# Layer norm of batches 1 and 2 moved to ScalarE, and the experts' first row tiles loaded one step earlier, in a fused attention and mixture-of-experts kernel

## The chip, the core and the metric

The kernel runs on one core of a Trainium2 chip. The metric is the time of one execution on the device in microseconds (us), as a median of several runs. TensorE is the matmul engine, VectorE (DVE), ScalarE (ACT) and GpSimd (POOL) are the other compute engines, and SyncE (SP) is used here only to issue DMAs.

## The reference

The input x has 8 batches of 512 rows of 128 numbers. Each row is layer-normalized; attention and a mixture of experts both read the normalized rows, and both results are added to x:

```python
xn = _layernorm(x, axis=-1)
x = x + _L0_attn_ref(xn, W_Q, W_K, W_V, W_O) + _L0_ffn_ref(xn, Wg, W1, W2, W3)
```

Attention has 16 heads of 8 dimensions with rotary positions on queries and keys. The router softmaxes 8 logits per row and takes the two best experts; an expert is `W2 (silu(W1 x) * (W3 x))` with 352 hidden units, and the two results are added with weights normalized to a sum of 1. Everything is float32.

## The kernel before

Each engine runs its own hand-written list of work, and semaphores order the engines among each other. The list is laid out as a pipeline of steps: `pipeline` calls `step(b, s)` for the batches b = -2 to 8, with 16 steps s for each. Steps of b = -2 and -1 fill the pipeline, those of b = 0 to 7 are the attention of batch b, one group of 4 heads by 128 keys in each step. Ahead of the attention of a group, the maximum of every query row is found: TensorE computes all scores once (line 597), VectorE reduces them with their sign turned (line 990), GpSimd splits the maxima into three bfloat16 terms (lines 1255 to 1258), TensorE turns them (line 498), ScalarE copies them into `mrow` (line 726), and the queue on SP moves them as rows into the stack of queries `q_st` (line 419, four DMAs). Then the score matmul (line 584) subtracts them by itself, and ScalarE's exponential (line 753) follows.

A batch's rows are normalized two batches ahead of its attention. `layer_norm(b)` on VectorE treats batch b + 2: statistics (lines 877 to 901, with a square root on ScalarE, line 803), then four instructions (line 926), one for each 128 rows, that subtract the mean and multiply by `rstd` into `xn`. It is called at step (-2, 0) for batch 0, at (-2, 6) for batch 1 and at (-1, 14) for batch 2; for batches 3 to 5 one of the four instructions stands in each of the steps 6 to 9. TensorE transposes `xn` (use "xnT", line 517), and GpSimd keeps a copy of it for the experts (line 1274). Batches 6 and 7 are normalized early for the router, on ScalarE in `center_late_rows`: a pass that adds the negated mean (line 791) and a pass that multiplies by `rstd` (line 797).

In the fill, VectorE multiplies the projections of batch 0 by cosine and sine (line 973) and splits the results (lines 936 to 940); the queue writes them to memory and loads the stacks (lines 351 and 371); the turned pairs of batch 1 (line 360) go to GpSimd, which splits that batch (lines 1285 to 1289). At (-1, 12) to (-1, 15) TensorE also computes the router's logits of the late rows (line 546), and ScalarE copies them (line 779); the first score matmul at (0, 0) waits for this copy and for the first group's rows of maxima.

GpSimd sends every token's row to its two experts' slots in memory with 64 indirect DMAs (line 1312, semaphore `second_sent` for the second half). After step (7, 5), `EXPERTS_AT`, every engine runs its part of `experts`: 71 tiles of 128 slots. For each tile the queue loads the rows (line 467), TensorE transposes them (line 668), VectorE copies the result (line 1156), TensorE multiplies by the gate and up weights (line 673, 2 x 3 matmuls), ScalarE copies those weights of the tile's expert two tiles ahead (line 830) and applies Silu (line 844), VectorE takes the product (line 1169), and TensorE does the down projection (line 685). There are four tile buffers `xt`. The queue's part of `experts` is

```python
wait(sp, second_sent, 16 * TILES)
def tile(j, d):
    if not peeled(j, d, 4):
        wait(sp, xT_copied, d + (j - 3))
    sp.dma_start(xt[j % 4][:], ...)
```

so the first four loads (`peeled`) wait only for the last send, but they stand on the queue behind what step (7, 5) issues, the four DMAs of line 419. TensorE's first transposition of the experts waits, besides its load, for every use of the shared bank up to this step, the last of which is ScalarE's copy into `mrow`.

Of the kernel before, what the change touches and what calls it, by code (L numbers as in the profile page):

```python
# [27 lines left out]
ALU = mybir.AluOpType  # L28
# [3 lines left out]
P = 128  # L32
B, L, D = 8, 512, 128
# [94 lines left out]
def block_kernel(nc, x, w_q, w_k, w_v, w_o, w_g, w1, w2, w3, cos_t, sin_t, ones_rows, out):  # L128
    with ExitStack() as ctx:
# [27 lines left out]
        stats = sb("stats", [P, TILES, 6])  # L157
        mv = sb("mv", [P, TILES, 2])
        var, root, rstd = sb("var", [P, TILES]), sb("root", [P, TILES]), sb("rstd", [P, TILES])
        neg_mean, idle = sb("neg_mean", [P, LATE * NT]), sb("idle", [P, 1])  # L160
        xn = sb("xn", [P, NT, D])
        xnT = sb("xnT", [P, L])
# [77 lines left out]
        q_written, k_written, stacks_loaded = sem("q_written"), sem("k_written"), sem("stacks_loaded")  # L240
        rows_kept, first_pairs = sem("rows_kept"), sem("first_pairs")
        q_turned, k_turned = sem("q_turned"), sem("k_turned")
        means_known, late_centered = sem("means_known"), sem("late_centered")
        late_made, late_turned, late_copied, late_logits, logits_kept = (
            sem("late_made"), sem("late_turned"), sem("late_copied"), sem("late_logits"), sem("logits_kept"))
# [82 lines left out]
        def _(sp):  # L328
# [59 lines left out]
            def step(b, s, d):  # L388

                if s == 0 and -1 <= b < B - 1 and b != 0:  # L390
                    write_parts(b + 1, d)
                if s == 2 and -1 <= b < B - 1 and b != 0:
                    load_stacks(b + 1, d)
                if (b, s) == (-1, 14):
                    write_parts(1, 0)
                if (b, s) == (0, 2):
                    load_stacks(1, 0)
                if (b, s) == (-1, 3) or s == 7 and 0 <= b < B - 2:
                    turn_pairs(0, b + 2)
                if (b, s) == (-1, 3) or s == 11 and 0 <= b < B - 2:  # L400
                    turn_pairs(1, b + 2)
                if s == 7 and 0 <= b + 1 < E:
                    load_expert(b + 1, d)
                if s == 6 and 0 <= b < 4:

                    wait(sp, consts, CONSTANTS)
                    quarter = SLOT_TILES // 4
                    for i in range(0, quarter, BLANKS):
                        first = at((quarter * b + i) * P, quarter * P, d)
                        sp.dma_start(slots[bass.ds(first, BLANKS * P)].rearrange("(t p) n -> p t n", p=P),  # L410
                                     blank[:]).then_inc(slots_blank, 16)
                for u in USES:
                    if u[0] == s and u[2] == "maxT" and active(b, u):
                        grp, n = GROUPS * b + u[3], use_no(b, "maxT", u[3], d)
                        wait(sp, misc_emptied, n + 1)
                        pb = (b + u[3] // GROUPS) % 2
                        for j in range(G):
                            first = HALF * (j % 2) + ROWS
                            sp.dma_start(q_st[pb][first:first + MTERMS, 2 * (u[3] % GROUPS) + j // 2, :],
                                         mrow[MTERMS * j:MTERMS * (j + 1), :]).then_inc(max_rows, 16)  # L420

                if (b, s) == (B - 1, RESULTS_AT[0]):
                    load_results(range(0, 1))
                if (b, s) == (B - 1, RESULTS_AT[1]):
                    load_results(range(1, 2))
                if (b, s) == (B - 1, 9):
                    load_results(range(2, 4))
                if (b, s) == (B - 1, 12):
                    store_batches()
# [21 lines left out]
            def store_batches():  # L451

                for c in range(B - 1):
# [3 lines left out]
                        sp.wait_ge(combined, DVE_COMBINES.index(c) + 1)  # L457
                    sp.dma_start(out_dram[c], x_sb[:, NT * c:NT * (c + 1), :]).then_inc(stored, 16)

            def experts():  # L460
                wait(sp, second_sent, 16 * TILES)

                def tile(j, d):

                    if not peeled(j, d, 4):
                        wait(sp, xT_copied, d + (j - 3))
                    sp.dma_start(xt[j % 4][:], slots[bass.ds((d + j) * P, P), :]).then_inc(
                        xt_loaded[j % 4], 16)

                expert_loop(sp, tile)  # L470

# [243 lines left out]
        def _(act):  # L715
# [26 lines left out]
            def step(b, s, d):  # L742
                live = 0 <= b < B
                if (b, s) == (-2, 0):
                    deviations(0)

                def exps(j0, j1):
                    for j in range(j0, j1):
                        n = 4 * (STEPS * b + s) + j
                        if j % 4 == 0 and n >= 8:  # L750
                            act.wait_ge(pv_done, at(n // 4 - 1, STEPS, d))
                        act.wait_ge(scores_made, at(n + 1, 4 * STEPS, d))
                        nc.scalar.activation(probs[:, n % 8, :], score_bank(b, s, j), ACT.Exp,  # L753
                                             scale=float(HD) ** -0.5).then_inc(probs_made, 1)

                n = STEPS * b + s - 1
                if n >= NT and n % NT == 0 and n // NT <= GROUPS * B:
                    copy_context(n // NT - 1, b, d)
                if live:
                    exps(0, 1)  # L760
                for u in uses(b, s - 1, "B"):
                    shared(b, u, d)
                if live:
                    exps(1, 4)
                for u in uses(b, s, "A"):
                    shared(b, u, d)
                if (b, s) == (-2, 7):
                    deviations(1)
                if (b, s) == (-1, 7):
                    deviations(2)  # L770
                    center_late_rows()
                    deviations(3)
                    nc.scalar.activation(idle[:], idle[:], ACT.Exp)
                if (b, s) == (-1, 8):
                    act.wait_ge(late_turned, 1)
                    nc.scalar.copy(probs[:, 0:LATE, :], ps_s[:, 0:LATE, :]).then_inc(late_copied, 1)
                if (b, s) == (-1, 15):
                    act.wait_ge(late_logits, 1)
                    nc.scalar.copy(logits[:, :, NT * (B - LATE):], ps_s[:, 0, 0:LATE * NT * E].rearrange(
                        "p (t e) -> p e t", e=E)).then_inc(logits_kept, 1)  # L780
                if (b, s) == (ROUTE, 6):

                    act.wait_ge(r_shift, 1)
                    nc.scalar.activation(r_e[:], r_s[:], ACT.Exp).then_inc(r_exp, 1)

            def center_late_rows():

# [70 lines left out]
        def _(dve):  # L858
# [54 lines left out]
            def layer_norm(b, d, tiles=range(NT)):  # L913
# [4 lines left out]
                if b == -1:  # L918
                    dve.wait_ge(x_second, 16 * 2)
                    statistics(1)  # L920
                if b + 2 >= 1 and 0 in tiles:
                    dve.wait_ge(misc_filled, use_no(b - 1, "xnT", 2, d) + 1)
                    dve.wait_ge(rows_kept, at(b + 2, 1, d))
# [455 lines left out]
```

## Time and profile before

| what | us |
|---|---|
| median of 3 runs | 626.87 |
| the runs | 627.27, 622.89, 626.87 |
| the profiled execution | 624.26 |
| its span, first to last instruction | 622.3 |

The profile is of one execution. Times in its rows are counted from the start of the span. A row of a timeline or of the chain names start, length, engine, line and tile, and a count of merged instructions; behind it may stand how long the engine was idle before and what ended that. PE is TensorE, PEclk is the clock granted to TensorE as a share of 2.4 GHz (0.50 is 1.2 GHz), SPq is the queue on SyncE. Matmuls are pipelined, so their rows overlap.

### The profile page before, as it was taken

How to read it: one execution, taken by the hardware profiler on the slowest of the kernel's cores; microseconds unless marked ns; L12 is line 12 of the kernel's file. 1: busy time of each engine (PE TensorE's matmuls, PEld its weight loads, DVE VectorE, ACT ScalarE, POOL GpSimd, SP SyncE). 2: the span in 40 equal slices, each digit the busy share in tenths (PEclk: the TensorE clock that was granted, in tenths of full speed). 3: DMA queues.
4: the chain of work that ended last, by engine and by line, in shares of the span. 5: the costliest groups of instructions: out<-in, count | busy, mean ns of one | idle time of the engine just before them, and what ended most of it. 6: DMA issues, size and time to landing. Idle time of an engine off the chain costs nothing.

```text
span 622.3 us, 14512 instructions
## 1 busy us (share of the span) xinstructions
PE 559.3 (90%) x4931; PEld 298.2 (48%) x4932; DVE 480.7 (77%) x872; ACT 418.4 (67%) x792; POOL 251.5 (40%) x400
## 2 busy tenths in 40 slices
PE   4468999999999998999999999996999999999984
PEld 2223333333333332232333333334999999999522
DVE  6987899799799789999988999984445454544585
ACT  1323878777787775578777888885566666656692
POOL 4234035025106203312775787760344444444330
PEclk9755999999999999799999999998999999999997
DMA  6564554762671672352175258111222222222384
GB/s 193 142 129 104 105 131 99 124 131 64 136 150 25 153 140 56 80 123 62 36 179 113 70 142 180 51 45 26 57 64 60 64 63 63 64 63 57 89 205 140
DMA packets 66733, 61.88 MB, mean 99 GB/s; under 512 B 7996, under 2 KB 60732, under 8 KB 65324
## 3 DMA queue, kind: packets, MB, share of 16 engines
q1 hardware_dynamic: 62360, 52.30, 37.0%
q0 software_dynamic: 4320, 8.89, 4.9%
q8 instruction: 32, 0.52, 0.4%
q14 instruction: 21, 0.17, 0.1%
HBM read 28.78 MB, written 28.32 MB: 92 GB/s over the span
## 4 chain that ended last, share of the span: by engine, by line
PE 62%; DVE 14%; ACT 13%; issue 5%; DMA 3%; SPq 2%; POOL 1%; ACTq 0%; POOLq 0%; DVEq 0%
PE ps L673 15%; PE ps L584 13%; PE ps L619 12%; ACT probs L753 10%; PE ps L685 8%; DVE negm L990 6%; PE ps L503 2%; PE ps L597 2%; PE ps L527 2%; PE ps L531 2%; DVE x_sb L1142 1%; PE ps L510 1%; PE ps L668 1%; ACT ctx_sb L809 1%; PE ps L498 1%
## 5 line engine op out<-in xcount | busy, mean ns | idle before, releaser
L753 ACT ACTIVATE probs<-ps 128x512 f32<-128x512 f32 x512 | 280.3, 598 | 86.6 <-PE ps L584 80.4
L990 DVE TENSOR_REDUCE negm<-ps 128x2 f32<-128x1024 f32 x256 | 307.1, 1221 | 33.2 <-PE ps L597 26.0
L597 PE MATMUL ps<-k_st,q_st 48*128 48x512 bf16 x512 | 171.4, 405 | 11.6 <-DVE negm L990 11.6
L584 PE MATMUL ps<-q_st,k_st 51*128 51x512 bf16 x512 | 173.9, 390 | 5.4 <-ACT probs L753 0.7
L619 PE MATMUL ps<-probs,v_st 128*32 128x256 f32 x2048 | 165.1, 394 | 9.5 <-ACT ctx_sb L809 4.3
L673 PE MATMUL ps<-xn,probs 128*118 128x128 f32 x852 | 107.2, 276 | 0.0
L1335 POOL DMA_INDIRECT results<-v_stage,y_to x71 | 68.1, 959 | 96.5 <-DVE v_stage L1162 94.2
L673 PEld LDWEIGHTS ps<-xn,probs 128*118 128x118 f32 x852 | 100.9, 186 | 0.0
L584 PEld LDWEIGHTS ps<-q_st,k_st 51*128 51x128 bf16 x512 | 40.3, 93 | 124.9 <-ACT probs L753 90.1
L1169 DVE TENSOR_TENSOR parts<-rest,ps 118x384 f32<-118x384 f32 x71 | 39.4, 555 | 77.9 <-PE ps L673 70.0
L619 PEld LDWEIGHTS ps<-probs,v_st 128*32 128x32 f32 x2048 | 41.2, 108 | 90.0 <-issue 82.5
L1312 POOL DMA_INDIRECT slots<-rows,slot x64 | 62.2, 972 | 20.8 <-issue 15.1
L1255 POOL CAST msplit<-negm 128x16 bf16<-128x16 f32 x32 | 6.8, 214 | 153.3 <-DVE negm L990 153.3
L830 ACT COPY probs<-w_sb 128x704 f32 x71 | 55.2, 779 | 19.2 <-PE ps L673 18.6
L844 ACT ACTIVATE rest<-ps 118x384 f32<-118x384 f32 x71 | 34.9, 491 | 44.8 <-PE ps L673 44.8
L685 PE MATMUL ps<-w_sb,parts 117*128 (+1 forms) x426 | 59.2, 275 | 0.6 <-DVE v_stage L1162 0.6
L685 PEld LDWEIGHTS ps<-w_sb,parts 117*128 117x128 f32 (+1 forms) x426 | 53.1, 191 | 0.8 <-issue 0.8
L597 PEld LDWEIGHTS ps<-k_st,q_st 48*128 48x128 bf16 x512 | 39.0, 94 | 19.1 <-DVE negm L990 17.1
L1285 POOL TENSOR_TENSOR rope_a<-rope_a,rest 128x512 f32<-128x512 f32 x14 | 17.8, 1270 | 45.4 <-DMA rest<-rope_b 41.8
L726 ACT COPY mrow<-ps 12x512 bf16<-12x512 bf16 x32 | 17.9, 559 | 11.3 <-PE ps L498 11.3
L668 PE MATMUL ps<-ident,xt 128*128 128x128 f32 x71 | 19.9, 280 | 5.9 <-DMA xt<-slots 5.4
L503 PE MATMUL ps<-ident,ctx_sb 128*128 128x128 f32 x128 | 21.0, 286 | 0.8 <-ACT ctx_sb L809 0.8
(154 smaller groups left out, 459.5 us busy)
## 6 DMA issues: line engine op xcount, KB each, us to landing
terms<-parts SPq DMA_DIRECT2D x32, 192.0 KB
q_st<-terms SPq DMA_DIRECT2D x14, 384.0 KB, 5.6
k_st<-terms SPq DMA_DIRECT2D x14, 384.0 KB, 9.2
slots<-blank SPq DMA_DIRECT2D x12, 387.0 KB, 5.9
xt<-slots SPq DMA_DIRECT2D x71, 64.5 KB, 1.8
terms<-parts SPq DMA_DIRECT2D x32, 128.0 KB
rest<-rope_b SPq DMA_DIRECT2D x56, 64.0 KB, 2.0
w_sb<-in_w SPq DMA_DIRECT2D x16, 176.0 KB
```

The source lines that it names most:

```text
L584: nc.tensor.matmul(score_bank(b, s, j), k_st[par][own, h // 2, kb * P:(kb + 1) * P], q_st[par][own, h // 2, :], start=True, stop=True).the ...
L597: last = nc.tensor.matmul(ps_m[:, 2 * half + hh, :], q_st[mb][own, 2 * mg + pr, qb * P:(qb + 1) * P], k_st[mb][own, 2 * mg + pr, :], start ...
L619: last = nc.tensor.matmul(ps_ctx[32 * j:32 * j + 32, cols], v_st[pb][:, pk, G * pg + j, :], probs[:, 4 * (ps_ % 2) + j, cols], start=(pk = ...
L673: last = nc.tensor.matmul(ps[0:WIDE, 2 * (j % 2) + k, c * P:(c + 1) * P], w_now[j % 2][:, HID * k + c * STRIDE:HID * k + c * STRIDE + WIDE ...
L685: last = nc.tensor.matmul(ps[:, 5, 0:D], hidT[j % 2][0:m, c * P:(c + 1) * P], w2_sb[0:m, bass.ds(e, 1), c, :].rearrange("p a n -> p (a n)" ...
L753: nc.scalar.activation(probs[:, n % 8, :], score_bank(b, s, j), ACT.Exp, scale=float(HD) ** -0.5).then_inc(probs_made, 1)
L830: nc.scalar.copy(w_now[j % 2].rearrange("p (k n) -> p k n", k=2), w13_sb[:, bass.ds(e, 1), :, :].rearrange("p a k n -> p (a k) n")).then_i ...
L844: nc.scalar.activation(gate[j % 2][0:WIDE], ps[0:WIDE, 2 * (j % 2), 0:CHUNKS * P], ACT.Silu).then_inc(gate_made, 1)
L990: nc.vector.tensor_reduce(negm[:, g % 2, qb, 2 * pr:2 * pr + 2], ps_m[:, 2 * half:2 * half + 2, :], axis=AX.X, op=ALU.max, negate=True).th ...
L1169: nc.vector.tensor_tensor(hidT[j % 2][0:WIDE], gate[j % 2][0:WIDE], ps[0:WIDE, 2 * (j % 2) + 1, 0:CHUNKS * P], ALU.mult).then_inc(hid_made, 1)
L1312: nc.gpsimd.indirect_dma_start(out=slots, out_offset=bass.IndirectOffsetOnAxis(ap=slot[:, k, t:t + 1], axis=0), in_=rows[:, t, :], in_offs ...
L1335: nc.gpsimd.indirect_dma_start(out=results, out_offset=bass.IndirectOffsetOnAxis(ap=y_to[j % UNROLL][:], axis=0), in_=y_sb[j % 4], in_offs ...
```

## The change

The normalization of batches 1 and 2 leaves VectorE. In its place VectorE writes the negated means of the batch into `own_mean` and returns. ScalarE gets `normalize(c)`: a pass of four instructions that adds the negated mean, and one of four that multiplies by `rstd`, called at step (-2, 7) for batch 1 and at (-1, 14) for batch 2. The waits for the transposes and for GpSimd's copy of the former `xn` move with it. The queue issues the loads of the experts' first four row tiles at step (7, 4), behind the wait for the last send, and no longer in `experts`.

```diff
--- before.py
+++ after.py
@@ -157,6 +157,7 @@
         stats = sb("stats", [P, TILES, 6])
         mv = sb("mv", [P, TILES, 2])
         var, root, rstd = sb("var", [P, TILES]), sb("root", [P, TILES]), sb("rstd", [P, TILES])
+        own_mean = sb("own_mean", [P, 2 * NT])
         neg_mean, idle = sb("neg_mean", [P, LATE * NT]), sb("idle", [P, 1])
         xn = sb("xn", [P, NT, D])
         xnT = sb("xnT", [P, L])
@@ -240,6 +241,7 @@
         q_written, k_written, stacks_loaded = sem("q_written"), sem("k_written"), sem("stacks_loaded")
         rows_kept, first_pairs = sem("rows_kept"), sem("first_pairs")
         q_turned, k_turned = sem("q_turned"), sem("k_turned")
+        own_means, own_centered = sem("own_means"), sem("own_centered")
         means_known, late_centered = sem("means_known"), sem("late_centered")
         late_made, late_turned, late_copied, late_logits, logits_kept = (
             sem("late_made"), sem("late_turned"), sem("late_copied"), sem("late_logits"), sem("logits_kept"))
@@ -419,6 +421,10 @@
                             sp.dma_start(q_st[pb][first:first + MTERMS, 2 * (u[3] % GROUPS) + j // 2, :],
                                          mrow[MTERMS * j:MTERMS * (j + 1), :]).then_inc(max_rows, 16)
 
+                if (b, s) == (B - 1, EXPERTS_AT - 1):
+                    sp.wait_ge(second_sent, 16 * TILES)
+                    for j in range(4):
+                        load_rows(j, 0)
                 if (b, s) == (B - 1, RESULTS_AT[0]):
                     load_results(range(0, 1))
                 if (b, s) == (B - 1, RESULTS_AT[1]):
@@ -457,15 +463,16 @@
                         sp.wait_ge(combined, DVE_COMBINES.index(c) + 1)
                     sp.dma_start(out_dram[c], x_sb[:, NT * c:NT * (c + 1), :]).then_inc(stored, 16)
 
+            def load_rows(j, d):
+                sp.dma_start(xt[j % 4][:], slots[bass.ds((d + j) * P, P), :]).then_inc(xt_loaded[j % 4], 16)
+
             def experts():
-                wait(sp, second_sent, 16 * TILES)
 
                 def tile(j, d):
 
                     if not peeled(j, d, 4):
                         wait(sp, xT_copied, d + (j - 3))
-                    sp.dma_start(xt[j % 4][:], slots[bass.ds((d + j) * P, P), :]).then_inc(
-                        xt_loaded[j % 4], 16)
+                        load_rows(j, d)
 
                 expert_loop(sp, tile)
 
@@ -766,6 +773,9 @@
                     shared(b, u, d)
                 if (b, s) == (-2, 7):
                     deviations(1)
+                    normalize(1)
+                if (b, s) == (-1, 14):
+                    normalize(2)
                 if (b, s) == (-1, 7):
                     deviations(2)
                     center_late_rows()
@@ -783,6 +793,23 @@
                     act.wait_ge(r_shift, 1)
                     nc.scalar.activation(r_e[:], r_s[:], ACT.Exp).then_inc(r_exp, 1)
 
+            def normalize(c):
+
+                act.wait_ge(own_means, c)
+                act.wait_ge(stat_seq, 3 * 2)
+                act.wait_ge(misc_filled, ORDER[(c - 3, "xnT", 2)] + 1)
+                act.wait_ge(rows_kept, c)
+                for t in range(NT):
+                    i = NT * (c - 1) + t
+                    last = nc.scalar.activation(xn[:, t, :], x_sb[:, NT * c + t, :], ACT.Identity,
+                                                bias=own_mean[:, i:i + 1])
+                last.then_inc(own_centered, 1)
+                act.wait_ge(own_centered, c)
+                for t in range(NT):
+                    last = nc.scalar.activation(xn[:, t, :], xn[:, t, :], ACT.Copy,
+                                                scale=rstd[:, NT * c + t:NT * c + t + 1])
+                last.then_inc(xn_made, 1)
+
             def center_late_rows():
 
                 first = TILES - LATE * NT
@@ -918,6 +945,10 @@
                 if b == -1:
                     dve.wait_ge(x_second, 16 * 2)
                     statistics(1)
+                if b < 1 and b != -2:
+                    nc.vector.tensor_scalar(own_mean[:, NT * (b + 1):NT * (b + 2)], mv[:, NT * (b + 2):NT * (b + 3), 0],
+                                            -1.0, None, ALU.mult).then_inc(own_means, 1)
+                    return
                 if b + 2 >= 1 and 0 in tiles:
                     dve.wait_ge(misc_filled, use_no(b - 1, "xnT", 2, d) + 1)
                     dve.wait_ge(rows_kept, at(b + 2, 1, d))
```

VectorE in the fill, from the end of batch 1's statistics to the rotary products of batch 0 (`rope_a` and `rope_b`). Before:

```order
20 L895 TENSOR_TENSOR rstd<-var,rstd 128x8
21 L897 TENSOR_TENSOR root<-rstd,root 128x8
22 L899 TENSOR_SCALAR root<-root 128x8
23 L901 RECIPROCAL rstd<-root 128x8
24 L926 TENSOR_SCALAR xn<-x_sb,mv,rstd 128x128 x4
25 L973 TENSOR_TENSOR rope_a<-ps,cos_sb 128x512
26 L973 TENSOR_TENSOR rope_b<-ps,sin_sb 128x512
```

With the change, the same place:

```order
20 L922 TENSOR_TENSOR rstd<-var,rstd 128x8
21 L924 TENSOR_TENSOR root<-rstd,root 128x8
22 L926 TENSOR_SCALAR root<-root 128x8
23 L928 RECIPROCAL rstd<-root 128x8
24 L949 TENSOR_SCALAR own_mean<-mv 128x4
25 L1004 TENSOR_TENSOR rope_a<-ps,cos_sb 128x512
26 L1004 TENSOR_TENSOR rope_b<-ps,sin_sb 128x512
```

The four instructions of 128 columns are gone, and one of 4 columns stands there. The same exchange is made among the reductions at step (-1, 14).

ScalarE at the end of the fill: the copy of the first maxima rows (`mrow`), the copy of the late rows' logits, and the first exponentials (`probs<-ps`). Before:

```order
21 L776 COPY probs<-ps 128x1024
22 L726 COPY mrow<-ps 12x512
23 L779 COPY logits<-ps 128x8x8
24 L753 ACTIVATE probs<-ps 128x512 x4
25 L730 COPY xnT<-ps 128x512
```

With the change:

```order
23 L786 COPY probs<-ps 128x1024
24 L733 COPY mrow<-ps 12x512
25 L804 ACTIVATE xn<-x_sb,own_mean 128x128 x4
26 L809 ACTIVATE xn<-xn,rstd 128x128 x4
27 L789 COPY logits<-ps 128x8x8
28 L760 ACTIVATE probs<-ps 128x512 x4
29 L737 COPY xnT<-ps 128x512
```

The eight new instructions stand between the two copies, so the copy of the logits is behind them.

The queue on SyncE from step (7, 1) to the start of the experts, with its waits (`q_st<-mrow` are rows of maxima, `xt<-slots` the loads of row tiles). Before:

```order
235 L419 DMA q_st<-mrow 3x512 [waits misc_emptied]
236 L419 DMA q_st<-mrow 3x512 x3
237 L419 DMA q_st<-mrow 3x512 [waits misc_emptied]
238 L419 DMA q_st<-mrow 3x512 x3
239 L467 DMA xt<-slots 128x129 [waits second_sent]
```

With the change:

```order
235 L421 DMA q_st<-mrow 3x512 [waits misc_emptied]
236 L421 DMA q_st<-mrow 3x512 x3
237 L467 DMA xt<-slots 128x129 [waits second_sent]
238 L467 DMA xt<-slots 128x129 x3
239 L421 DMA q_st<-mrow 3x512 [waits misc_emptied]
240 L421 DMA q_st<-mrow 3x512 x3
241 L467 DMA xt<-slots 128x129 [waits xT_copied] x4
```

The first four loads and their wait have moved ahead of the four DMAs of step (7, 5).

## Rows read from the trace of the kernel before

**Rows 1.** The page: chain by engine, and the granted clock in 40 slices.
```profile
PE 62%; DVE 14%; ACT 13%; issue 5%; DMA 3%; SPq 2%; POOL 1%; ACTq 0%; POOLq 0%; DVEq 0%
...
PEclk9755999999999999799999999998999999999997
```
**Rows 2.** The chain in order of time, in the fill: start, length, what.
```profile
13.42 1.11 DVE xn L926 x4
...
50.30 1.69 DVE xn L926 x4
...
53.78 0.52 PE ps L546 x2
...
54.65 0.58 PE ps L584
```
**Rows 3.** TensorE's timeline in the fill: start, length, then the instruction.
```profile
13.20 1.23 PE L531 MATMUL ps<-xnT,wqr 128*128 128x512 f32 x2
...
20.07 0.83 PE L517 MATMUL ps<-ident,xn 128*128 128x128 f32 x4 [3.93 <-DVE rope_b L973]
```
**Rows 4.** VectorE's timeline in the fill.
```profile
15.04 0.68 DVE L973 TENSOR_TENSOR rope_b<-ps,sin_sb 128x512 f32<-128x512 f32 x1
...
26.91 0.17 DVE L1009 TENSOR_SCALAR neg_mean<-mv 128x8 f32<-128x8 f32 x1
27.00 0.69 DVE L978 TENSOR_TENSOR rope_a<-ps,cos_sb 128x512 f32<-128x512 f32 x1
```
**Rows 5.** ScalarE's timeline in the fill.
```profile
20.94 0.59 ACT L730 COPY xnT<-ps 128x512 f32<-128x512 f32 x1 [8.65 <-PE ps L517]
...
27.12 2.45 ACT L791 ACTIVATE rows<-x_sb,neg_mean 128x128 f32<-128x128 f32 x8 [1.32 <-DVE neg_mean L1009]
...
54.34 0.21 ACT L779 COPY logits<-ps 128x64 f32<-128x64 f32 x1 [6.90 <-PE ps L546]
```
**Rows 6.** The queue's timeline in the fill: the first group's maxima rows.
```profile
47.47 2.88 SPq L419 DMA_DIRECT2D q_st<-mrow  x4
```
**Rows 7.** The chain in order of time, at the start of the experts.
```profile
425.60 0.16 ACT mrow L726
...
428.51 1.81 DMA xt<-slots
...
430.37 0.49 PE ps L668
...
431.82 2.56 PE ps L673 x12
...
437.85 1.31 PE ps L673 x12
...
439.94 1.31 PE ps L673 x12
```
**Rows 8.** ScalarE's timeline at the start of the experts.
```profile
426.34 1.46 ACT L830 COPY probs<-w_sb 128x704 f32 x2 [0.59 <-issue]
427.81 1.28 ACT L844 ACT_TABLE_LOAD   x1
```
**Rows 9.** VectorE's timeline there: the first product of gate and up.
```profile
434.50 0.56 DVE L1169 TENSOR_TENSOR parts<-rest,ps 118x384 f32<-118x384 f32 x1 [2.28 <-PE ps L673]
```
**Rows 10.** GpSimd's timeline: the last send of token rows.
```profile
416.08 0.96 POOL L1312 DMA_INDIRECT slots<-rows,slot  x1 [0.30 <-issue]
```
**Rows 11.** Stretches: length, busy by engine (instructions), granted clock, DMA share, GB/s.
```profile
60.00:62.00 2.00, 2.00 (x22) 0.54 (x16) 0.83 (x2) 0.96 (x2) 0.00 (x0) 0.65 0.01 4
...
250.00:255.00 5.00, 5.00 (x35) 1.33 (x36) 4.93 (x6) 2.57 (x5) 4.56 (x5) 0.50 0.00 0
...
428.00:430.00 2.00, 0.00 (x0) 0.00 (x0) 0.00 (x0) 1.10 (x1) 0.00 (x0) 1.00 0.14 36
430.00:432.00 2.00, 1.10 (x4) 0.84 (x5) 0.49 (x4) 0.00 (x0) 0.00 (x0) 0.51 0.41 99
```
**Rows 12.** TensorE's timeline at the fall of the clock near 249 us.
```profile
249.49 0.61 PE L597 MATMUL ps<-k_st,q_st 48*128 48x512 bf16 x2 [0.73 <-DVE negm L990]
```

## The prediction

> **What bounds the kernel now.** I read the page first. TensorE holds 62% of the chain of work that ended last, VectorE 14% and ScalarE 13% [rows 1]. Such shares say nothing of two short stretches, so I then read the chain in order of time at the two places that the diff touches.
>
> The first is the fill, before batch 0's attention starts. There the chain is not on TensorE. It runs over VectorE: the four normalizing instructions of batch 1 (from 13.42 us), the rotary multiplications and splits of batch 0, then over the queue and the DMAs to GpSimd, back to VectorE, where batch 2's four normalizing instructions (50.30, 1.69 us) stand between two reductions, then to the router's matmuls of the late rows (end 54.30) and to the first score matmul at 54.65 [rows 2]. The reader should see that both normalizations are on the chain, while ScalarE stands still: it has nothing in the 8.65 us before 20.94, and before 54.34 it waits 6.90 us [rows 5].
>
> The second is the start of the experts. ScalarE's copy of the maxima rows ends at 425.76; the queue then issues four row DMAs for them, and only at 428.51 the first load of a row tile, which lands at 430.32; TensorE's first transposition starts at 430.37 [rows 7]. TensorE has waited 5.4 us by then, and the granted clock is 0.51 right after [rows 11], which is the 1.2 GHz level: the first twelve weight matmuls take 2.56 us, those from 437.85 on take 1.31 [rows 7]. From there to the end of the loop TensorE repeats one pattern, so what is won at its start stays won.
>
> **The change, part by part.** *Batch 1's normalization leaves VectorE.* Removed: 1.11 us [rows 2]. Added: one small instruction; the like of it (the negated means of the late rows) starts 0.09 us before its successor [rows 4], so I charge 0.1. This does not give 1.0 us. The first rotary product could start at about 13.5 and end at 14.2, but the second one reads the second projection, whose matmuls end at 13.20 + 1.23 = 14.43 [rows 3]. It began at 15.04 [rows 4] and can begin at 14.47: **0.57 us**. From there to the reductions VectorE, queue and GpSimd stand back to back, and I let all of it move by 0.57.
>
> ScalarE takes the work over in its idle time: eight instructions of the same two forms and width take 2.45 us [rows 5], 0.306 each, so two passes of four take 2.5 us, from about 13.6 to 16.1. TensorE wants the result at 20.07 at present [rows 3], at 19.5 then: 3.4 us of cover. If it were gone, each us of lateness would be paid whole.
>
> *Batch 2's normalization leaves VectorE.* Removed 1.69, added 0.1: the reduction behind it comes 0.57 + 1.59 = 2.16 us sooner, and so do the late router's matmuls, 54.30 - 2.16 = 52.14. What is late next is ScalarE. It may start when the negated means are there: 50.30 - 0.57 + 0.17 = 49.90, and its two passes end at 52.43 with hand-overs. Behind them on ScalarE stand the copy of the late logits and then the first exponentials; the first score matmul waits for that copy. It starts at 52.45 instead of 54.34 [rows 5]: **the fill is worth 1.9 us**, 0.3 of the 2.16 going to the new wait. The other thing that this matmul waits for, the rows of maxima, is issued from 47.47 to 50.35 [rows 6], 0.57 sooner then; if the last landing takes the 1.81 us of a row tile [rows 7] it is there by 51.6 and hidden. It has landed by 54.3 in this trace, so at worst it would hold the start at 53.7 and leave 0.6.
>
> The trace shows no ScalarE pass in this place. From one side, GpSimd runs beside it here, and VectorE's own four took 1.69 against 1.11 earlier [rows 2]; were ScalarE slowed by as much (1.5 times), the passes would end 1.25 us later and the gain would be 0.65. From the other, no slowdown and a wait hidden whole: 2.16. I take 1.9, as the rows of the same form ran beside a busy VectorE too. Then the clock: it is low in most of the fill [rows 1] and rises between 60 and 62 (0.65 [rows 11]), after TensorE has come to work without breaks. If it rises at the same place in the work, 1.9 stands; at the same time of day, about half of the 1.9 us moved is spent at the slower level: 0.9; one stretch sooner: up to 2.9. Both ends go into the range.
>
> The Trainium skill (ScalarE: Activation LUTs, rules for kernel authors) says that plain additions and multiplications belong on VectorE, not ScalarE. By the rows it is right on the instruction (2.5 against 1.1 to 1.7 us); by that rule alone the edit would lose about 0.8 to 1.4 us per batch. The chain says that VectorE's time is paid for here and ScalarE's is idle, and the sum goes by the chain.
>
> *The loads of the first four row tiles move.* On the queue they now stand ahead of the maxima rows of step 5, behind a wait for the last send of token rows. That send is issued at 416.08 and takes 0.96 [rows 10]; with a landing like a row tile's it is done by about 419, and four issues at under 0.4 us plus a landing put the tiles there by 422 to 423. Queued behind the wait are the maxima rows, which are not ready before 425.76 anyway, and which TensorE reads only after the experts: no cost.
>
> So TensorE no longer waits for a load but for ScalarE's copy, at 425.76; with a register load I put the first transposition at 426.1 instead of 430.37, 4.3 us sooner. Then follow the steps at the full clock: two transpositions with VectorE's copies between them, to 427.2; the first expert weights are copied from 426.34, 0.73 us each, to 427.8 [rows 8]; the first matmul block runs 427.25 to 428.6, the second 428.7 to 430.0. ScalarE's table load stands at 427.81 for 1.28 us [rows 8] and is now last: the first Silu runs 429.1 to 429.6, VectorE's product (0.56 us long [rows 9]) ends at 430.2, its copy of the next transposed tile at 430.65, the fourth transposition and the down projection follow, and the third block starts at 431.55 instead of 437.85 [rows 7]: **6.3 us**. At the half clock throughout it is the 4.3 us of the first step, and 2.8 if the clock falls later and takes 7 us of the loop with it, as it did here up to 437.
>
> What decides is whether the clock holds. It was still full after 5 us without a matmul and fell then [rows 11]; the new break is 1.2 us, then two short transpositions up to 427.25. Against that, it also fell at about 249 behind a break of only 0.73 us [rows 12] and stayed at 0.50 up to 255 [rows 11]. I take the full clock, as the page's row of the clock has no other fall between 62 us and the experts [rows 1]. The Trainium skill (TensorE: Matmul & The Clock Gate, part 1) says that the throttled state is the default and activity lifts it; by that rule a shorter break favours the full clock, and the row at 249 is the one that does not fit.
>
> **Sum.** 1.9 + 6.3 = 8.2 us. The profiled execution took 624.26 us (its span is 622.3, so 1.96 lie around it): 616.1. The median of the runs shown, 626.87, lies 2.6 above that execution, so I forecast 618.7 on its footing, 1.3% less. The runs shown lie 4.4 us apart.
>
> **Rivals.**
> - *The clock falls at the experts' start after all.* For it: the fall at 249. Against it: the far shorter break. Gain 1.9 + 2.8 to 4.3 = 4.7 to 6.2, so 620.7 to 622.2.
> - *ScalarE's passes or the maxima rows take the place of the removed wait.* For it: my own sum has ScalarE last by 0.3 us. Against it: 2.5 us of work start 2.2 us ahead of what they must meet, so the excess is small. The rule of the Trainium skill weighed above (ScalarE: Activation LUTs) would show here. The fill gives 0.3 to 0.9: about 620.
> - *The early load does not start the experts early*, because TensorE waits for something that the load covers today, such as its register load or the weights. For it: nothing was ever seen to wait there. Against it: ScalarE's own copies begin at 426.34. Gain 1.9: 625.0.
> - *Slower: the expert loop stays at the half clock.* Its place is the loop from 427 on. A block at half clock costs 1.25 us more, the rest of a tile some 0.7, so 2 us per tile; from about four tiles more than today it eats the 8.2 us, from about seven the kernel is over 1% slower, some 634. Against it: both half-clock stretches with a busy TensorE here ended after about 7 us.
>
> **How the numbers follow.** Forecast 0.50; clock falls 0.24; the fill's wait is replaced 0.14; no early start 0.06; slower 0.06. About 1% of this kernel, 6.3 us, is what a measurement can tell from no change. Over 1% faster: nearly all of the first, half of the third, a tenth of the second, together 0.58. Within 1%: 0.38, most of the second and fourth. Slower: 0.04. The range runs from the forecast with the clock rising sooner in the fill (617.7) and half of the runs' scatter, 615.8, to the worst of the second case with the poorest fill (3.1 us of gain), 623.7.
>
> **What would show it.** Right: VectorE's second rotary product near 14.5; the late logits' copy on ScalarE right behind the second pass, near 52.4; the first score matmul near 52.8; the first load of a row tile before 421 and the first transposition within 1 us of the copy of the maxima rows; twelve matmuls in about 1.3 us from the first block on. Wrong: a clock of 0.5 there, a first transposition that still waits for a load, or a loop with more than the 2.09 us per tile that lie between its blocks now [rows 7].

## The result and the profile after

| | before | after |
|---|---|---|
| median of 15 runs, us | 626.87 | 619.10 |
| lowest to highest, us | 622.36 to 629.92 | 615.99 to 622.86 |
| the profiled execution, us | 624.26 | 617.27 |
| its span, us | 622.3 | 615.5 |

The ratio is 0.9887, with a 95% interval of 0.9864 to 0.9911: 7.1 us less (5.6 to 8.5); the two medians lie 7.8 apart. The shares of the chain and the clock by slices hardly differ from those of before [rows 1]:

```profile
PEclk9755999999999999799999999998999999999997
...
PE 62%; DVE 15%; ACT 13%; issue 5%; DMA 2%; SPq 1%; ACTq 0%
```

So the two stretches have to be read by themselves. VectorE's timeline in the fill, which answers to [rows 2, 4]:

```profile
10.06 1.65 DVE L904 BATCH_NORM_STATS2 stats<-x_sb 128x6 f32<-128x128 f32 x8 [1.44 <-DMA x_sb<-in_x]
...
14.05 0.17 DVE L949 TENSOR_SCALAR own_mean<-mv 128x4 f32<-128x4 f32 x1
...
14.79 0.69 DVE L1004 TENSOR_TENSOR rope_b<-ps,sin_sb 128x512 f32<-128x512 f32 x1
...
47.15 2.36 DVE L1021 TENSOR_REDUCE negm<-ps 128x2 f32<-128x1024 f32 x2 [0.16 <-PE ps L604]
49.43 0.95 DVE L949 TENSOR_SCALAR own_mean<-mv 128x4 f32<-128x4 f32 x1
50.29 3.47 DVE L1021 TENSOR_REDUCE negm<-ps 128x2 f32<-128x1024 f32 x3
```

The same four-column instruction takes 0.17 us for batch 1 and 0.95 us for batch 2. GpSimd's timeline shows what runs beside the second:

```profile
39.22 1.26 POOL L1316 TENSOR_TENSOR rope_a<-rope_a,rest 128x512 f32<-128x512 f32 x1 [15.86 <-DMA rest<-rope_b]
...
49.20 1.15 POOL L1320 TENSOR_TENSOR parts<-rest,parts 128x512 bf16<-128x512 f32 x1
```

VectorE's instruction ends at 49.43 + 0.95 = 50.38, GpSimd's at 50.35. ScalarE's timeline, which answers to [rows 5]:

```profile
14.26 1.28 ACT L804 ACTIVATE xn<-x_sb,own_mean 128x128 f32<-128x128 f32 x4 [1.42 <-DVE own_mean L949]
15.57 1.28 ACT L809 ACTIVATE xn<-xn,rstd 128x128 f32<-128x128 f32 x4
...
50.41 1.28 ACT L804 ACTIVATE xn<-x_sb,own_mean 128x128 f32<-128x128 f32 x4 [3.75 <-DVE own_mean L949]
51.72 1.28 ACT L809 ACTIVATE xn<-xn,rstd 128x128 f32<-128x128 f32 x4
52.90 0.19 ACT L789 COPY logits<-ps 128x64 f32<-128x64 f32 x1
```

The passes take 1.28 us each at 50.41, where GpSimd has just ended (50.35), and the copy of the late logits now stands right behind them. The first score matmul, in TensorE's timeline, comes 1.46 us sooner than in [rows 2]:

```profile
13.35 1.40 PE L538 MATMUL ps<-xnT,wqr 128*128 128x512 f32 x2
...
19.83 0.66 PE L524 MATMUL ps<-ident,xn 128*128 128x128 f32 x4 [3.37 <-DVE rope_b L1004]
...
53.19 0.58 PE L591 MATMUL ps<-q_st,k_st 51*128 51x512 bf16 x1 [0.50 <-issue]
```

At the experts' start the chain in order of time, which answers to [rows 7]:

```profile
424.26 0.16 ACT mrow L733
424.42 0.75 issue
425.18 0.31 PE ps L675
...
426.31 1.78 PE ps L680 x12
428.09 0.21 PE ps L675
428.31 2.46 PE ps L680 x12
...
431.54 1.31 PE ps L680 x12
...
433.63 1.31 PE ps L680 x12
```

No load stands in it: the queue issued the four loads from 416.85. The windows (columns as in [rows 11]) show the clock at half behind 427 us:

```profile
60.00:62.00 2.00, 2.00 (x16) 0.35 (x20) 1.85 (x5) 1.49 (x4) 0.00 (x0) 0.53 0.01 4
62.00:64.00 2.00, 2.00 (x23) 0.74 (x23) 1.93 (x4) 1.80 (x4) 0.00 (x0) 1.00 0.01 5
...
424.00:426.00 2.00, 0.30 (x1) 0.16 (x2) 0.72 (x3) 1.41 (x3) 0.00 (x0) 1.00 0.00 2
426.00:428.00 2.00, 1.99 (x14) 2.00 (x15) 0.35 (x2) 1.97 (x3) 0.00 (x0) 0.78 0.01 5
428.00:430.00 2.00, 2.00 (x11) 2.00 (x10) 0.82 (x3) 1.38 (x3) 0.00 (x0) 0.50 0.27 66
```

Where the time went, by three marks. The copy of the maxima rows ends at 424.42 instead of 425.76: 1.34 us, nearly all of the 1.46 from the fill. The third block starts 7.12 us behind that copy instead of 12.09: 4.97 us. Together that is 437.85 - 431.54 = 6.31. The last 0.5 of the 6.8 us of span lies in the loop and the last results, which the change doesn't touch.

### The profile page after: what moved, and what is told of

Its sections match the earlier page's. It is cut to its first block, busy times and chain, and to the rows that moved or that the text cites. A ratio compares the mean times of both kernels' runs of the same rounds, so it can differ in the third digit from the quotient of the medians.

```text
span 615.5 us, 14524 instructions
## 1 busy us (share of the span) xinstructions
PE 557.4 (91%) x4931; PEld 297.2 (48%) x4932; DVE 478.3 (78%) x866; ACT 423.5 (69%) x808; POOL 251.2 (41%) x400
## 4 chain that ended last, share of the span: by engine, by line
PE 62%; DVE 15%; ACT 13%; issue 5%; DMA 2%; SPq 1%; ACTq 0%
PE ps L680 15%; PE ps L591 13%; PE ps L626 13%; ACT probs L760 10%; PE ps L692 8%; DVE negm L1021 7%; PE ps L604 2%; PE ps L510 2%; DVE x_sb L1173 1%; PE ps L517 1%; PE ps L538 1%; PE ps L675 1%; PE ps L534 1%; ACT ctx_sb L836 1%; PE ps L505 1%
## 5 line engine op out<-in xcount | busy, mean ns | idle before, releaser
L1343 POOL DMA_INDIRECT slots<-rows,slot x64 | 62.2, 972 | 20.8 <-issue 14.7
```

What stands on the lines that cost most here:

```text
L1343: nc.gpsimd.indirect_dma_start(out=slots, out_offset=bass.IndirectOffsetOnAxis(ap=slot[:, k, t:t + 1], axis=0), in_=rows[:, t, :], in_offs ...
```

## The experiments

Theory ahead of them: the fill and the experts' start are two separate gains; VectorE's small instruction is held by GpSimd's; and the experts' start is set by ScalarE's table load as long as the clock holds. Rivals: the small instruction is long by itself; the projections or ScalarE hold the fill; the half clock is the price of starting early. Each mark below is from one profiled execution. Three distances serve throughout; the third runs from the end of the copy to the start of the third block in the chain:

| kernel | statistics to second rotary product | GpSimd's first rotary sum to first score | copy of maxima rows to third block | clock, 426 to 432 us |
|---|---|---|---|---|
| before | 5.85 | 14.65 | 12.09 | fell |
| the change | 4.73 | 13.97 | 7.12 | fell |
| e1, normalization alone | 4.66 | 13.98 | 10.88 | fell |
| e2, loads alone | 5.58 | 14.66 | 6.00 | held |
| e6, batch 1 alone, with loads | 5.18 | 14.66 | 6.00 | held |
| e7, batch 2 alone, with loads | 5.83 | 14.07 | 5.99 | held |
| e5, GpSimd later | 4.65 | 13.19 | 7.12 | fell |
| e3, means early | 4.73 | 13.04 | 6.00 | held |
| e4, TensorE filled | 4.62 | 13.97 | 6.00 | held |
| e8, fill busy | 5.02 | 16.38 | 7.12 | fell |
| e9, means early and filled | 5.52 | 13.05 | 6.03 | held |
| e10, and registers early | 4.71 | 13.11 | 5.30 | held |

In TensorE's timeline every block starts 0.16 or 0.17 us sooner than in the chain; some of the expectations below count from there (5.83 for 6.00).

**Each half of the change alone.** In e1 the loads go back to their place behind the maxima rows; in e2 the normalization goes back to VectorE.

```diff
 # e1
-                if (b, s) == (B - 1, EXPERTS_AT - 1):
-                    sp.wait_ge(second_sent, 16 * TILES)
-                    for j in range(4):
-                        load_rows(j, 0)
...
             def experts():
+                wait(sp, second_sent, 16 * TILES)
...
 # e2
-                    normalize(1)
-                if (b, s) == (-1, 14):
-                    normalize(2)
...
-                if b < 1 and b != -2:
...
-                    return
```

> The two normalizations go to ScalarE, the row-tile loads stay where they were. Theory (the two halves of the change are independent, and most of the gain is at the experts' start): first score matmul at 53 to 53.5 us against 54.65 before, the copy of the maxima rows at the experts' start ends at about 424.4, the first transposition still waits for its load until about 429.0, the third weight block starts near 436.5; 1.3 us or 0.2% faster in all. Rival (the fill is where the time goes, the experts' start only follows): 4 us or more.

> VectorE keeps both normalizations, only the four loads move. Theory: the fill as before (first score matmul near 54.65), the copy of the maxima rows ends near 425.8, the first transposition starts 0.76 us behind it and the third weight block 7.1 us behind it, as in the changed kernel, instead of 12.1: 5 us or 0.8% faster; 6.3 us if the clock does not fall in the first block. Rival (the loads were hidden by something else): under 2 us.

Measured: e1 622.28 us, ratio 0.997 [0.9949, 0.9992], about 1.9 us; e2 618.72, ratio 0.9914 [0.9887, 0.9941], about 5.4 us. The sum of the two, 7.3, agrees with the 7.1 of the whole: within these intervals they add up. The chain of e1 at the experts shows the load back in its place:

```profile
427.21 1.82 DMA xt<-slots
429.03 0.04 issue
429.08 0.49 PE ps L672
```

And the chain of e2 has ScalarE's table load last, at the full clock:

```profile
427.42 0.78 ACT probs L835
428.19 0.02 issue
428.21 1.28 ACT L849
429.49 0.01 issue
429.50 0.50 ACT rest L849
...
432.14 1.31 PE ps L678 x12
```

**Each batch alone**, with the early loads in both.

```diff
 # e6: batch 2 back on VectorE
-                if (b, s) == (-1, 14):
-                    normalize(2)
-                if b < 1 and b != -2:
+                if b == -1:
 # e7: batch 1 back on VectorE
-                    normalize(1)
-                if b < 1 and b != -2:
+                if b == 0:
```

> Only batch 1 goes to ScalarE; batch 2 stays on VectorE; the loads are moved as in the change. Theory (batch 1 is worth what the second projection and the landing of x leave): the second rotary product starts 4.6 to 4.8 us behind the start of the statistics of batches 1 and 2, against 5.6 to 5.9 with batch 1 on VectorE; from there to the first score matmul as before. Rival (the second projection always holds it back to within 0.6 us): it starts no sooner than 5.2 us behind the statistics.

> Only batch 2 goes to ScalarE; batch 1 stays on VectorE; the loads are moved as in the change. Theory: the second rotary product 5.6 to 5.9 us behind the start of the statistics, as before; at step (-1, 14) the 4-column instruction takes 0.9 us and the next reduction starts 2.1 us behind the start of the last one ahead (2.85 with batch 2's four instructions on VectorE); the late logits' copy stands behind ScalarE's second pass and the first score matmul is 6.0 to 6.2 us behind the first of the two reductions, against 6.7 before. Rival (ScalarE eats the gain): 6.7.

Measured, one execution each: 619.18 and 619.67 us. The second column of the table separates them: batch 2's edit takes 0.6 to 0.7 us out of the stretch from GpSimd to the first score, batch 1's nothing there. In e6 the rival came (5.18): VectorE waits for the second projection ahead of the second rotary product:

```profile
15.20 0.69 DVE L1002 TENSOR_TENSOR rope_b<-ps,sin_sb 128x512 f32<-128x512 f32 x1 [0.49 <-PE ps L538]
```

The kernels with batch 1 on VectorE show 5.58 to 5.85 in the first column. Against them batch 1's edit wins 0.9 to 1.2 us where the projection ends early and 0.1 to 0.8 where it holds (e6; e8, below; e9). The two matmuls of that projection take 1.77 us in e6 and 1.91 in e8 and e9, against 1.02 in e1 to e5 and e10; the granted clock reads 1.00 in all of them, so what makes them longer stays open.

**What makes the small instruction long.** In e5 GpSimd waits for the means before it splits batch 1's keys; in e3 one instruction makes the means of both batches right behind the statistics, before the attention's reductions begin.

```diff
 # e5, on GpSimd
+                    if (b, s) == (-1, 13):
+                        pool.wait_ge(own_means, 2)
 # e3, on VectorE
-                    nc.vector.tensor_scalar(own_mean[:, NT * (b + 1):NT * (b + 2)], mv[:, NT * (b + 2):NT * (b + 3), 0],
-                                            -1.0, None, ALU.mult).then_inc(own_means, 1)
+                    if b == -1:
+                        nc.vector.tensor_scalar(own_mean[:], mv[:, NT:3 * NT, 0], -1.0, None,
+                                                ALU.mult).then_inc(own_means, 2)
```

> The changed kernel, but GpSimd starts its split of batch 1's keys only when the negated means of batch 2 are written, so that it stands still beside that VectorE instruction. Theory (the 0.95 us of that 4-column instruction is a wait for the GpSimd instruction beside it): it takes 0.17 us and the next reduction starts 0.1 us behind it; ScalarE's passes and the first score matmul come 0.8 us sooner, counted from the first of the two reductions ahead of it. Rival (the instruction is slow behind a reduction whatever GpSimd does): it stays at 0.9 us or more.

> The changed kernel, but the negated means of batches 1 and 2 are written by one instruction behind batch 1's statistics. Theory (the 0.95 us of the 4-column instruction at step (-1, 14) is a wait for GpSimd's instruction beside it, and it and ScalarE's late start set the first score matmul): VectorE goes from reduction to reduction there without a break, ScalarE's passes for batch 2 run right behind the copy of the first maxima rows (46.7 to 49.3) and the late logits' copy no longer stands behind them; first score matmul 0.9 to 1.2 us earlier than 53.19. Rival (the matmul then waits for the rows of maxima): under 0.4 us earlier. In time 0.0 to 0.2% below the changed kernel.

VectorE's timeline of e5 (616.13 us in its one execution), with GpSimd standing still until 49.60:

```profile
49.36 0.16 DVE L949 TENSOR_SCALAR own_mean<-mv 128x4 f32<-128x4 f32 x1
49.43 3.48 DVE L1021 TENSOR_REDUCE negm<-ps 128x2 f32<-128x1024 f32 x3
```

0.16 us against 0.95, and the first score 0.8 sooner: the instruction is not long, it is held. In e7 it began nearer to the end of GpSimd's instruction and took 0.50; in e8 (below) GpSimd had ended 0.63 us ahead of it, and it took 0.16. The Trainium skill (SBUF — State Buffer, section "SBUF: two separate sides") says that VectorE and GpSimd share a pair of ports, that for some forms of VectorE's instructions whichever of the two engines starts first holds the pair for its whole instruction while the other is blocked, and that ScalarE never waits for it. The traces agree on both: VectorE's instruction ends 0.03 us behind GpSimd's, and ScalarE's passes take 1.28 us beside the same splitting (49.60 to 52.77 in e5, where they start at 49.56; in e3 from 46.38).

In e3 there is no break between the reductions at all, and ScalarE's copy waits for TensorE again, not for its own passes. VectorE's timeline of e3, and ScalarE's passes beside GpSimd's splitting (45.09 to 50.17):

```profile
46.97 5.75 DVE L1022 TENSOR_REDUCE negm<-ps 128x2 f32<-128x1024 f32 x5 [0.16 <-PE ps L604]
...
46.38 1.27 ACT L804 ACTIVATE xn<-x_sb,own_mean 128x128 f32<-128x128 f32 x4
47.69 1.28 ACT L809 ACTIVATE xn<-xn,rstd 128x128 f32<-128x128 f32 x4
```

The first score starts at 52.07, 1.12 sooner than in the change (0.93 counted from GpSimd's first sum). The time: 616.89 us, ratio 0.9867 [0.984, 0.9893], which overlaps that of the change. The profiled execution shows why one trace can't decide it: the clock rose only in the stretch 64 to 66 (0.89; 0.50 ahead of it), 12 us behind the first score, against 9 in the change. From the first score to the copy of the maxima rows e3 took 373.8 us, the change 371.2; 1.5 of these 2.6 us are there by ScalarE's second copy of maxima rows, 22 us behind the first score.

**Filling TensorE.** e4 adds three matmuls of 352 columns that nothing reads around the first two transpositions of the experts; e8 adds sixteen of 128 columns in the last eight steps of the fill, to have the clock high there.

```diff
 # e4
+                pe.wait_ge(max_found, 2 * min(STEPS * B, STEPS * (B - 1) + EXPERTS_AT + 1 + 2 * NT) - 1)
+                keep_busy(2)
...
+                keep_busy(1)
                 turn(1, 0)
 # e8, twice a step
+                    if b == -1 and s >= 2 * NT:
+                        nc.tensor.matmul(ps[:, 6, 0:P], ident[:], cos_sb[:, 0:P], start=True, stop=True)
```

> The changed kernel with three matmuls of 352 columns that nobody reads, two ahead of the experts' first transposition and one ahead of the second, so that TensorE's break there is filled. Theory (the half clock in the first two blocks comes from the break, and costs about 1.3 us): granted clock 1.00 from 423 to 432, both blocks 1.3 us, third block 5.6 to 6.0 us behind the copy of the maxima rows instead of 7.1. Rival (the table load or the weights' copy sets the third block, not the clock): clock 1.00 and the third block still about 7 us behind. Second rival (the break does not matter to the clock): it falls all the same.

> The changed kernel with 16 matmuls of 128 columns that nobody reads, one behind each pair of the maxima's matmuls in the last eight steps of the fill. Theory (the half clock up to 60 to 64 us comes from TensorE's idle share in the fill, and the first steps of the attention pay for it): granted clock 1.00 before the first score matmul, the steps of group 0 at 3.0 us instead of 3.3 to 4.4, 1 to 2.5 us or 0.2 to 0.4% below the changed kernel. Rival (these steps are bound by ScalarE or VectorE, not by the clock): the clock is up and the steps are as long. Second rival (the extra matmuls are on the path): the reductions in the fill come 0.3 us or more apart and the gain is eaten.

e4: 615.76 us, ratio 0.986 [0.9832, 0.9887], which overlaps that of the change. The chain at the experts is e2's again, and the clock is 1.00 throughout:

```profile
426.19 1.17 ACT L879
...
430.11 1.31 PE ps L687 x12
```

That the clock held in e4, and in e9 and e10 with the same filling, fits the theory; but it held in four of the seven kernels with early loads and no filling too, so that the filling holds it is not shown.

e8 missed: 619.14 us, ratio 0.9894 [0.9862, 0.9926], no gain over the change. Its windows:

```profile
36.00:40.00 4.00, 3.19 (x18) 1.57 (x16) 3.96 (x5) 0.00 (x0) 0.03 (x1) 0.99 1.01 208
40.00:44.00 4.00, 2.94 (x15) 1.51 (x14) 4.00 (x4) 0.00 (x0) 3.71 (x5) 0.86 0.35 93
44.00:50.00 6.00, 6.00 (x28) 4.16 (x27) 4.61 (x5) 0.58 (x1) 5.49 (x10) 0.50 0.02 4
```

The clock was high up to about 43 us and at half from 44 to 62, and there the added matmuls stood on the path: the reductions at 49 to 55 us came 1.5 us apart instead of back to back. This is the second rival. Whether the first steps of the attention gain by a high clock was not tested, since the clock did not stay high.

**The best of both, and the registers.** e9 is e3 and e4 together. e10 also loads the registers that hold the experts' numbers earlier: three on ScalarE one step before, one on TensorE ahead of its waits.

```diff
 # e10 against e9
+                if (b, s) == (B - 1, EXPERTS_AT - 1):
...
+                    for j in (0, 1, 2):
+                        act.reg_load(expert[j], ex_i[0:1, j:j + 1])
...
-                for j in (0, 1, 2):
-                    load_expert(j, 0)
```

> The change plus the two edits that each helped: one 4-column instruction on VectorE makes the negated means of batches 1 and 2 right behind their statistics, and TensorE runs three matmuls (352 columns, their results are read by nothing) around the first two transpositions of the experts. Theory, that the two terms are separate and add up: the first score matmul starts near 52.1 (53.19 in the change, 53.42 with the filled start alone), the clock stays at 1.00 from 422 to 438, the third block stands 5.8 us behind the copy of the maxima rows, and the time is 1.1 us under the filled start alone: 614.7, ratio 0.984. Rival, that the fill's earlier start is eaten by a later rise of the clock there (it rose some 12 us behind the first score with the means early, some 8 without): the copy of the maxima rows stays at 424 to 426 in the profiled execution, and the time is 615.8 to 617.

> The same as the kernel beside it, and the registers with the experts' numbers are loaded one step sooner on ScalarE (three loads) and ahead of its waits on TensorE (one load). Theory, that the 0.59 us without a releaser ahead of ScalarE's two copies of expert weights and most of the 0.65 to 0.75 us ahead of the first transposition are those register loads: the copies start within 0.2 us of the copy of the maxima rows, the table load and the first Silu come 0.4 to 0.5 us sooner, and the third block stands 5.3 to 5.4 us behind that copy (5.83 with the loads in their place): 0.5 us less time. Rival, that the idle time is the wait itself or the fetch of new instructions: nothing moves, 5.8 us. A second rival, that another instruction is last as soon as the table load is sooner: the Silu moves by 0.5 and the third block by less.

e9: 614.88 us, ratio 0.9814 [0.9777, 0.9851], an interval wholly below that of the change, so this version beats both kernels. Its profiled execution was one of its longest (617.48; the lowest was 613.25), and its row in TensorE's timeline says where that went:

```profile
385.58 0.39 PE L591 MATMUL ps<-q_st,k_st 51*128 51x512 bf16 x1 [2.65 <-DMA q_st<-mrow]
```

The maxima rows of one group landed late (5.24 us behind the last issue), TensorE stood for 2.65 us, and the clock was at half from 388 to 390. The first score came at 52.65 and not at 52.1, as the second projection held VectorE by 0.80 us.

e10: 615.67 us, ratio 0.9837 [0.9796, 0.9877], not to be told from e9 by time. ScalarE's timeline shows the step itself:

```profile
424.89 0.56 ACT L741 COPY mrow<-ps 12x512 bf16<-12x512 bf16 x1
425.35 1.45 ACT L868 COPY probs<-w_sb 128x704 f32 x2
426.83 1.28 ACT L880 ACT_TABLE_LOAD   x1
```

The 0.59 us between the two copies [rows 8] is gone, the table load begins 1.38 us behind the copy of the maxima rows instead of 2.07 (e9), and the third block follows 5.30 us behind it instead of 6.03. The register loads, with the two waits that moved along, were the idle time. They are worth 0.7 us at this place, where the theory said 0.5, and less than the timing can resolve. The chain now runs over TensorE's own work there, the filling matmuls among it.

## Why the prediction hit the time, and which of its steps missed

The forecast was 618.7 us and the median 619.1, but two steps missed and part of the agreement is luck. In the profiled pair the predicted sum was 8.2 us and the difference of the executions 7.0; over all executions it is 7.1 by the ratio.

- **Batch 1, 0.57 us.** In absolute time it came out as 0.25 (15.04 to 14.79). The mechanism was right: the limit that the prediction set, the end of the second projection, held. But in the execution after, the projection ended at 13.35 + 1.40 = 14.75 and not at 14.43, and the second rotary product began 0.04 us behind it. It could hardly have begun sooner, as x landed 0.87 us later too, which no part of the change explains (statistics began between 9.7 and 10.3 in all the kernels, at 9.19 only before). The statistics-to-product distance fell by 1.12, as the removed instructions did.
- **Batch 2: "Removed 1.69, added 0.1".** This step failed. The four-column instruction took 0.95 us in its place, since GpSimd held it, and was priced from a row where GpSimd had nothing to do beside it [rows 4]. Of the 1.33 us that the prediction's terms leave for this batch, 0.68 came in the change; 1.46 with GpSimd out of the way (e5) and 1.61 with the instruction moved ahead (e3). The prediction had the clue: it read VectorE's own 1.69 against 1.11 as GpSimd's doing, and then applied it to ScalarE alone, which isn't slowed (1.27 and 1.28 in e3).
- **ScalarE last by 0.3.** It is last, by 0.15: 0.50 us between the last late logits and the first score, 0.35 before. The rival in which its passes eat the gain did not come.
- **The fill, 1.9 us.** 1.46 in the profiled pair, made up of 0.25, of 0.68, and of 0.53 from the transfers between them, which the change doesn't touch: from the second rotary product to GpSimd's first sum, 23.8 to 25.0 us passed in these kernels. By time it is 1.9 (e1, interval 0.5 to 3.2).
- **The loads at no cost, and the first transposition at 426.1.** The loads cost nothing: the maxima rows are issued at 424.44, 0.02 us behind the copy. The transposition came 0.76 us behind the copy, not 0.34; this is hidden, as the table load sets the end.
- **The table load last, third block 5.8 us behind the copy.** With the clock held the table load is last, as forecast, and the third block follows 6.0 us behind the copy in e2, e3, e4, e6, e7 and e9: 6.1 us less than before, against 6.3. The sum left 0.9 us from the end of VectorE's copy of the transposed tile to the third block; e2 shows 1.28, with that copy 0.2 us sooner than the sum had it.
- **"I take the full clock".** This step missed in the profiled execution: the clock fell at 427 us and the gain there was 5.0. The fall costs 1.12 us (7.12 against 6.00). It was a toss: with early loads and no filling it fell in the change, e5 and e8 and held in e2, e3, e6 and e7. What the rival paid for the fall was off too: it gave 2.8 to 4.3 us of gain where 5.0 came, since only the second block was at half clock as a whole. Timed, the loads are worth 5.4 us (3.7 to 7.1).

The misses, 0.3 and 0.65 us in the fill and 1.3 at the experts' start, were partly made up by the 0.53 of the transfers and 0.5 at the end. The lower end of the range is a slip that nothing hangs on: 617.7 less half of 4.4 is 615.5. What decides on which side the clock comes out stays open: the break ahead of the first transposition was 1.53 or 1.54 us in all seven kernels, those in which it fell and those in which it held.

## What to carry to other kernels

Price a small instruction by what runs beside it at its new place, not by its length elsewhere; where it must not be held, put it where the other engine does not hold it (here right behind the statistics, where GpSimd runs short instructions only: 0.9 us). When a wait on a path is removed, write down which instruction is last next, and by how much; that arithmetic (table load, 5.8 us forecast, 6.0 measured) was the most exact part here. A stall of TensorE cost its own length and, in some executions, 1.1 us at half clock afterwards. With a few matmuls across the break that nothing reads the clock held in three executions out of three, which is a reason to try it, not yet a proof; and in the fill, where TensorE had no time for them, they were on the path (e8).

## What the runs showed of the hardware

- The same VectorE instruction of four columns took 0.16 us where GpSimd stood still (e5, e8) and 0.50 or 0.95 us where GpSimd's 1.15 us subtraction ran beside it, and then it ended within 0.03 us of GpSimd's instruction.
- The clock rose 7 to 10 us behind the first score in most executions and 12 us behind it in e3, e6, e7 and e10. From the first score to the copy of the maxima rows at the experts' start the first kind took 370.4 to 371.9 us (without e9, which had the late landing) and the second 373.5 to 374.1, with the same work. The distance from the first score to ScalarE's second copy of maxima rows behind it is 19.7 to 20.8 us in the first kind and 21.8 to 21.9 in the second, so that 1 to 2 us of this lie at the rise, as much as the fill's whole gain. Where the rest lies was not followed.
- Three register loads on ScalarE, with two waits ahead of them, take 0.7 us at the experts' start, which the trace shows as 0.59 us of idle time without a releaser (e9, e10).
- One late landing of maxima rows cost 2.65 us of TensorE's time and a stretch at half clock in the middle of the attention (e9).
